# An attention kernel of token-level ladders: queries and keys updated together, split between VectorE and GpSimd

### What is the reference?

```python
xn = layernorm(x) ; xn = layernorm(xn) * gamma + beta
q, k, v = heads(xn @ Wq), heads(xn @ Wk), heads(xn @ Wv)
alpha = sigmoid(heads(xn @ Wa + ba))
k = k / max(norm(k), 1e-12)
S = a_t[..., None] * S + k_t[..., None] * v_t[..., None, :]   # for each token
o_t = einsum('bhji,bhj->bhi', S, q_t)
x = x + layernorm(out @ Wo + layernorm(x))
x = x + layernorm(experts(x) + shared(x))
```

### What does the change do?

The attention half is rewritten. Queries and keys of a pair lie beside each other in one tensor Z, so that one instruction updates both; VectorE makes it for the first pair, and GpSimd for the second from level 2 on. Level products are made head by head, with 64 rows each, and a level 0 makes the diagonal. Key norms come from squares in the other orientation and a small product (item "s"), the second-time projections "n" and "m" are gone. Outputs and states of a half are made in the half that follows (phase "p" is the second half of the group before). Normalizations are applied by ScalarE, and the square roots for them are made by GpSimd. The core of the diff:

```diff
+            BESIDE = {(0, 0): [("r", "p0"), ("r", "p1"), ("w", "p0")],
+                      (0, 1): [("w", "p1"), ("kv", "p")],
+                      (0, 2): [("k", 2), ("q", 2), ("a", 2)],
+                      (0, 3): [("f", "p"), ("k", 3)],
+                      (0, 4): [("s", 1), ("q", 3), ("a", 3)],
+                      (0, 5): [("o", 0), ("v", 0)],
+                      (0, 6): [("o", 1), ("v", 1)],
+                      (0, 7): [("t", 0), ("v", 2), ("v", 3)],
+                      (1, 0): [("r", "a0"), ("r", "a1"), ("w", "a0")],
+                      (1, 1): [("w", "a1"), ("kv", "a")],
+                      (1, 2): [("k", 4), ("a", 4)],
+                      (1, 3): [("f", "a"), ("a", 5)],
+                      (1, 4): [("q", 4), ("k", 5)],
+                      (1, 5): [("q", 5), ("s", 2)],
+                      (1, 6): [("x", 0)],
+                      (1, 7): [("l", 0)]}
...
+            def scale_halves(engine, p, sz):
+                z = halves(p, sz)
+                return engine.tensor_tensor(z, z, run_products(p, sz).unsqueeze(3).broadcast_to([P, 2, GT // sz // 2, sz]), ALU.mult)
...
+                            for t in range(NT):
+                                for b in range(0, P, CB if l < BLOCKS else 2 * sz):
+                                    for h in range(2):
+                                        if l == 0:
+                                            cols = slice(t * P + b, t * P + b + CB)
+                                            out = bank[b:b + CB, h, (i * NT + t) * CB:(i * NT + t + 1) * CB]
+                                            last = nc.tensor.matmul(out, keys(p, h, cols), Q0[h * DH:(h + 1) * DH, i, cols], start=True, stop=True)
+                                        elif l < BLOCKS:
+                                            cols, n = slice(t * P + b, t * P + b + CB), CB // 2
+                                            out = bank[b:b + CB, h, (i * NT + t) * n:(i * NT + t + 1) * n]
...
+                        for c, l in STEPS:
+                            if l > 1:
+                                pool.wait_ge(s.lv_done, lv(c, l, 1))
+                                if c:
+                                    pool.wait_ge(s.t_ready, l - 1)
+                                scale_halves(nc.gpsimd, 2 * c + 1, LEVELS[l]).then_inc(s.up_pool, 1)
+                            if (c, l) == (0, 1):
+                                roots(pool, link, COMING, s.in_stat, s.in_root)
+                            elif (c, l) == (0, 3):
+                                one_run(2)
+                            elif (c, l) == (0, 4):
+                                key_norms(1)
+                            elif (c, l) == (0, 5):
+                                one_run(3)
+                            elif (c, l) == (0, 7):
+                                gate_products(1)
+                            elif (c, l) == (1, 0) and not final:
+                                input_remainder(pool, s, 1 - hf)
+                            elif (c, l) == (1, 1) and not first:
+                                roots(pool, link, ATTENDED, s.out_stat, s.out_root)
+                            elif (c, l) == (1, 2) and not first:
+                                pool.wait_ge(s.normed, 1)
+                                nc.gpsimd.tensor_tensor(group_of(X, g - 1), group_of(X, g - 1), OSUM[:, :, :], ALU.add).then_inc(s.x_new, 1)
+                            elif (c, l) == (1, 4) and not first:
+                                roots(pool, link, FED, s.x2_stat, s.x2_root)
+                            elif (c, l) == (1, 5) and not final:
+                                one_run(NP_)
                         if not final:
+                            one_run(NP_ + 1)
+                            gate_products(2)
+                            key_norms(2)
...
+                        for c, l in STEPS:
+                            if l:
+                                for i in range(2 if l == 1 else 1):
+                                    update(c, l, i)
+                            if l < BLOCKS:
+                                merge(c, l)
```

More of the change, by code:

```diff
@@ L48 @@
 CB = 32
-BANK = {l: 1 - l % 2 for l in range(1, len(LEVELS))}
+NL = len(LEVELS)
+ZW = GT + P // 2
+MASK_AT = {1: CB}
+for l in range(2, BLOCKS):
+    MASK_AT[l] = MASK_AT[l - 1] + 2 * NT * (CB // 2 // LEVELS[l - 1])
+NMASK = MASK_AT[BLOCKS - 1] + 2 * NT * (CB // 2 // LEVELS[BLOCKS - 1])
+HEADS_OUT = [(4 * c + 2 * b, 4 * c + (1 if b else 3)) for c in range(2) for b in range(2)]
+LOADED = 7 + 2 * NP_
 T_AT = {2: 0, 4: 256, 8: 384, 16: 448, 32: 480, 64: 496, 128: 504}
@@ L284, in split3, with output_tiles @@
             return nc.tensor.matmul(out, wh, xh, start=False, stop=True)
-        def output_product(s, bank):
-            for t in range(NT):
+        def output_tiles(s, bank, tiles):
+            for t in tiles:
                 for p in range(NP_):
@@ L291, in output_product @@
                                             start=(p == 0), stop=(p == NP_ - 1))
-            last.then_inc(s.wo_done, 1)
+            if tiles[-1] == NT - 1:
+                last.then_inc(s.wo_done, 1)
         def add_residual(v, s, bank, slot):
@@ L382, in build @@
             V = sbuf(att, "V", [P, NT, H * DH])
-            AT = sbuf(att, "AT", [P, 2, NT * 2, P])
+            AT = sbuf(att, "AT", [P, 2, 2, NT, P])
+            AC = sbuf(att, "AC", [P, 2, 2, 2, NT, CB])
             KTOK = sbuf(att, "KTOK", [P, 2, NT, P])
[L385 to L388, removed]
+            S = sbuf(att, "S", [P, NP_, 2 * NT + 1, DH])
@@ new lines, in build, with statistics, roots @@
+            PLAIN = {COMING: 0, ATTENDED: 2, FED: 3}
+            TWICE = 1
+            def statistics(link, lane, src, done):
+                for t in range(NT):
+                    last = nc.vector.bn_stats(STA[:, lane, t, :], src(t))
+                link(last)
+                for t in range(NT):
+                    last = nc.vector.bn_aggr(MVA[:, lane, t, :], STA[:, lane, t, :])
+                last.then_inc(done, 1)
+            def roots(pool, link, lane, stats, done):
+                pool.wait_ge(stats, 1)
+                mean, var = MVA[:, lane, :, 0], MVA[:, lane, :, 1]
+                at, n = PLAIN[lane], 2 if lane == COMING else 1
+                rs, nb = RSA[:, at:at + n, :], NBA[:, at:at + n, :]
+                if n == 2:
+                    nc.gpsimd.tensor_scalar(VAR[:, 1, :], var, 1 + LN_EPS, LN_EPS * LN_EPS, ALU.mult, ALU.add)
+                link(nc.gpsimd.tensor_scalar(VAR[:, 0, :], var, LN_EPS, None, ALU.add))
+                nc.gpsimd.tensor_tensor(rs, VAR[:, 0:n, :], HALF[:, 0:n * NT].rearrange("p (n t) -> p n t", t=NT), ALU.pow)
+                link(nc.gpsimd.tensor_scalar(nb, mean.unsqueeze(1).broadcast_to([P, n, NT]), -1.0, None, ALU.mult))
+                nc.gpsimd.tensor_tensor(nb, nb, rs, ALU.mult).then_inc(done, 1)
@@ L392, in take_input, with apply @@
+            def apply(row, src, dst):
+                for t in range(NT):
+                    last = nc.scalar.activation(dst(t), src(t), ACT.Identity, scale=RSA[:, row, t:t + 1], bias=NBA[:, row, t:t + 1])
+                return last
             def take_input(act, s, got, slot):
@@ L484, in attention_block @@
+            TAILING = [("r", "b0"), ("r", "b1"), ("w", "b0"), ("w", "b1"), ("kv", "b"), ("f", "b")]
+            STEPS = [(c, l) for c in range(2) for l in range(NL)]
             def attention_block(g, hf, start=False, first=False, final=False):
                 s, other = A[hf], A[1 - hf]
-                left_out = lambda it: first and it[0] in "xl" or final and (it in NEXT or it[0] == "t") or start and it not in NEXT
-                items = [it for it in sum(FIRST, []) + BETWEEN + sum(SECOND, []) + END if not left_out(it)]
@@ L500, in attention_block @@
-                mg = lambda c, l, i: (c * (BLOCKS - 1) + l - 1) * 2 + i + 1
-                pl = lambda c, l, i: (c * (NL - BLOCKS) + l - BLOCKS) * 2 + i + 1
+                phases = ([] if first else ["p"]) + ["a"] + (["b"] if final else [])
+                half_of = lambda ph: 0 if ph == "a" else 1
+                parity = lambda ph: 1 - hf if ph == "p" else hf
+                kv_tiles = lambda ph: NT if parity(ph) == 0 else NT - 1
+                nth = lambda ph: phases.index(ph)
+                before = lambda ph: sum(2 * kv_tiles(q) for q in phases[:nth(ph)])
@@ new lines, in attention_block, with wanted @@
+                s_at = lambda ph, t, i: before(ph) + 2 * t + i + 1
+                def wanted(it):
+                    kind, n = it
+                    coming = kind in "kqa" and n >= NP_ or it == ("s", 2)
+                    if start:
+                        return coming
+                    of_before = kind in "xlo" or kind in ("r", "w", "kv", "f") and n[0] == "p"
+                    return not (first and of_before or final and (coming or kind == "t"))
```

(179 more changed lines are left out.)

609 lines of the change are left out of this document (237 added, 372 removed).

### Where does the old version spend its time?

One profiled execution on the slowest core, in us unless ns is written; L12 is line 12 of the kernel. 1 busy time (PEld: TensorE's weight loads), 2 busy tenths in 40 slices (PEclk: granted clock), 3 DMA queues, 4 the chain that ended last, 5 costly groups with the idle time before them and its releaser, 6 DMA issues. The chain is left out here.

```text
span 1830.7 us, 47434 instructions
## 1 busy us (share of the span) xinstructions
PE 1505.6 (82%) x18608; PEld 1137.3 (62%) x18608; DVE 1374.0 (75%) x3266; ACT 948.8 (52%) x1944; POOL 1053.5 (58%) x954
## 2 busy tenths in 40 slices
PE   3787877877878787788777778777799999999997
PEld 2565656655656565665556656556567777777775
DVE  3988978778797897878779698787866566655664
ACT  3455444554545545354454445544356666566664
POOL 3656545554465554555556456454457667666675
PEclk9889988988988989898899899897899999999999
DMA  6000000000000000000000000000000000000000
GB/s 183 3 2 2 2 2 2 2 1 2 2 2 2 2 2 2 2 2 2 2 2 2 2 2 1 2 3 1 1 6 7 12 6 11 6 6 11 6 7 18
DMA packets 17549, 15.23 MB, mean 8 GB/s; under 512 B 2672, under 2 KB 14816, under 8 KB 17376
## 3 DMA queue, kind: packets, MB, share of 16 engines
q1 hardware_dynamic: 17376, 12.59, 2.4%
HBM read 8.39 MB, written 4.19 MB: 7 GB/s over the span
## 5 line engine op out<-in xcount | busy, mean ns | idle before, releaser
L1319 POOL TENSOR_TENSOR HGL<-HG,HGH 128x512 fp32r<-128x512 f32 x224 | 289.8, 1298 | 175.3 <-ACT HGH L1264 171.6
L1016 POOL TENSOR_TENSOR Q<-Q,TT 128x512 f32<-128x512 f32 x160 | 212.8, 1330 | 240.3 <-PE L L566 180.8
L914 DVE TENSOR_TENSOR K<-K,TT 128x256 f32<-128x256 f32 x384 | 274.7, 720 | 60.9 <-PE L L566 36.7
L566 PE MATMUL L<-Q,K 128*32 128x32 f32 x10240 | 150.2, 209 | 107.6 <-DVE Q L1016 47.0
L566 PEld LDWEIGHTS L<-Q,K 128*32 128x32 f32 x10240 | 122.1, 121 | 186.5 <-issue 64.9
L1355 DVE TENSOR_TENSOR TU<-SG,U 128x512 f32<-128x512 f32 x176 | 119.8, 681 | 146.4 <-PE U L284 80.4
L816 POOL TENSOR_TENSOR RN<-N,HALF 128x8 f32<-128x8 f32 x64 | 109.0, 1721 | 172.4 <-POOLq L503 172.4
L1271 ACT ACTIVATE SG<-G 128x512 f32<-128x512 f32 x224 | 133.1, 594 | 116.3 <-PE G L284 116.3
L571 PE MATMUL L<-Q,K 128*32 128x64 f32 (+1 forms) x1536 | 124.9, 257 | 66.6 <-DVE Q L1016 47.9
L1020 POOL TENSOR_TENSOR Q<-Q,AL 128x1024 f32<-128x1024 f32 x63 | 164.6, 2623 | 21.5 <-ACT AL L685 21.5
L1264 ACT ACTIVATE HGH<-HG 128x512 fp32r<-128x512 f32 x224 | 140.8, 629 | 60.8 <-DVE HG L1359 56.5
(11 more groups left out here) (184 smaller groups left out, 3903.3 us busy)
## 6 DMA issues: line engine op xcount, KB each, us to landing
out<-X SPq DMA_DIRECT2D x16, 256.0 KB, 2.3
GUR<-in_L_ffn_w_gate SPq DMA_DIRECT2D x1, 704.0 KB, 18.1
GUR<-in_L_ffn_w_up SPq DMA_DIRECT2D x1, 704.0 KB, 6.0
WD<-in_L_ffn_w_down SPq DMA_DIRECT2D x1, 704.0 KB, 5.4
X<-in_L_attn_x SPq DMA_DIRECT2D x1, 256.0 KB, 2.8
Q<-in_L_attn_Wq SPq DMA_DIRECT2D x1, 256.0 KB, 3.0
Q<-in_L_attn_Wk SPq DMA_DIRECT2D x1, 256.0 KB, 3.7
Q<-in_L_attn_Wv SPq DMA_DIRECT2D x1, 256.0 KB, 4.0
```

The source lines that it names most:

```text
L566: last = nc.tensor.matmul(L[i][b:b + CB, at + t * CB:at + (t + 1) * CB], k[:, b:b + CB], q[:, :, b:b + CB].rearrange("p h (m two s) -> p h ...
L914: nc.vector.tensor_tensor(k, k, t, ALU.mult).then_inc(s.k_up, 1)
L1016: return engine.tensor_tensor(q, q, t, ALU.mult)
L1319: nc.gpsimd.tensor_tensor(HGL[0:rows, n % RING, :], HG[0:rows, n % RING, :], HGH[0:rows, n % RING, :].bitcast(F32), ALU.subtract).then_inc ...
```

### How long did it take before?

| | before |
|---|---|
| median of the runs | 1834.37 us |
| the profiled execution's own time, and its span | 1832.86 us, 1830.7 us |
| TensorE products busy | 1505.6 us (82%), 18608 |
| TensorE weight loads busy | 1137.3 us (62%) |
| VectorE busy | 1374.0 us (75%), 3266 |
| ScalarE busy | 948.8 us (52%), 1944 |
| GpSimd busy | 1053.5 us (58%), 954 |
| TensorE's granted clock, mean | 0.92 |

### Did it help?

The kernel now needs 5.5% more time.

With the change the kernel takes 1934.8 us (median of four runs, 1931.9 to 1937.3), before 1834.3 us: the ratio is 1.0548, 95% interval 1.052 to 1.0577. It is slower by 100 us.

A forecast was written before the change was run, and what follows sets the result against it. The ladder of level products and updates, mostly on VectorE, was taken as the bound. Halves of 27 and 26 us, 9 tail, 6 waits give 68.5 us a group, 6.5 less, times 15.5 is 100 us: 1735 us, range 1675 to 1815.

The forecast's parts named there:

- the sum: Attention group: two halves, tail, and waits with block change add to 68.5 us, 6.5 less; times 15.5 is 100 us.
- about 27 us for the first half, 26 for the second up to its last level: Attention group without its tail: forecast times of its two halves, before waits and block change.
- the 9 for the end: Group's end: GpSimd's update, first run, gate products and power stand alone after the last level, about 9 us.
- the 6 for waits: Attention group: 6 us allowed for waits and block change.
- way to slower: Attention group: split products at full record price and GpSimd late make it 77 us, 1865 in all; slower 0.13.
- VectorE leaves the path: Attention group: joint updates and dropped passes cut VectorE from 61 to about 25 us, so it no longer sets time.
- TensorE stays near 57 to 62 us a group: Attention group: projections saved against split level products, level zero and key squares added leave TensorE's time near 57 to 62 us.
- Eight projections of three products: TensorE, per attention group: 24 products of up to 0.52 us go, saving some 10 us.
- The split: Level products by head plus level zero: about 1730 records instead of 736, at most 12 us more TensorE time a group.
- The products for the key squares: TensorE, per attention group: 16 added products cost about 4 us.
- GpSimd late at each level: Slower case's second half: GpSimd's 12 updates of 1.32 us, expected hidden behind products, delay each level; slower 0.13.
- The group before: Attention group in the old kernel: taken as 75 us, since the 150 us stretch holds two.

### Why was the prediction wrong?

The prediction was 1735 us (1675 to 1815), faster; measured were 1934.8 us, slower. The main cause of the 100 us of slowdown is GpSimd's work behind the last level of each group, with TensorE idle: with that work moved to VectorE and one level earlier, the kernel took 1837.7 us, the time of before. The gain that should have stood against it didn't come because the level products, split by head, take more than twice the instructions, 1472 records a group for 736, and 256 more for the level 0: with the second head's products left out the changed kernel took 1721.6 us, and with the split alone put into the kernel before, that kernel took 1948.2 us instead of 1837.4, a loss of like size.

- The step that failed is the sum: "about 27 us for the first half, 26 for the second up to its last level", 53 us for a group without its end. Two groups in turn took 73.1 and 73.6 us there, of which TensorE was busy for about 62. They could not have taken 53: the same text had TensorE busy for 57 to 62 us a group, and a stretch can't be shorter than the busy time of an engine that works in it. With 62 us in place of 53, the 9 for the end and the 6 for waits, the sum is 77 us, the size that the text had kept for its way to slower.
- The remaining 5 us of the 82.5 measured are waits that the text sized too small: 6 us a group, measured 11.2 us besides the ends. The text had no term for TensorE's waits for instructions inside the groups: the pauses without a releaser are 15.7 us in two groups, 3.7 before. They took back 12 of the 16 us that the shorter ladder had won.
- VectorE leaves the path, from 61 to about 25 us a group: right. It is busy for 26.5 us, and TensorE's waits for others' results fell from 22.7 to 6.7 us in two groups.
- TensorE stays near 57 to 62 us a group: right in size, 62.0 us, but by terms that were off and offset each other. Eight projections of three products less were put at some 10 us; as the records overlap, they were worth about 6.4 us a group (24 products at 1.59 us for six). The split was put at "at most 12 us more"; the level products' busy time rose by 4.7 us a group (34.4 to 43.8 us in two), so that bound held for busy time. The products for the key squares, put at about 4 us, took 4.5. By its own terms the text could have come to 65.5 us (59.5 less 10, 12 and 4 more).
- In the kernel before, the split alone brought 736 records more and cost 6.6 us a group (14 groups of 83.4 us for 76.8), waits included.
- About 9 us of GpSimd alone at the end of a group: right in kind and size. In a turn of two groups TensorE stood idle for 10.8 and 7.3 us there. Before, the same kind of work lay beside projections by token and the second half's outputs, and the idle ends were 4.1 and 0.3 us. The prediction had put those 9 us into its sum.
- GpSimd late at each level, one half of the text's way to slower, did not happen: with all updates on VectorE the kernel took 1877.3 us, but a group between its ends took 75.0 us and not less than 73.6, and the gain lay at the ends, which fell to 2.6 and 5.5 us.
- The group before was taken as 75 us; it measured 76.8 us (a turn of 153.6 us), which is small beside the rest.

What stays open: the span outside the 14 groups from one transpose of the next group's input to the next is 23.5 us longer than before, and it stayed so with the end's work moved. It lies mainly in the last group, which takes 81.3 us (1280.27 to 1361.52) where it took 65.1; 5.3 us of that are the outputs of its second half, left to make behind its last level, 14.4 us where it had 9.1 us before. The rest of it was not tried. No run held the granted clock, which fell from 0.89 to 0.81 in a turn of two groups; but over the runs the time doesn't go with it: 0.83 with the end's work moved (75.9 us a group), 0.78 with one head's products (69.3 us), 0.91 with the split alone in the kernel before (83.4 us).

That the pauses are waits for the loading of instructions is shown by the trace: all 60 of them from 200 to 1100 us end 1.2 to 1.9 us after a packet of 16384 bytes has landed on the instruction queue, and so do all 48 with the split alone in the kernel before. That queue moved 4.57 MB where it was 2.44, and the pauses almost vanish when half of the short products are left out (1.9 us in 900 us for 52.1). Why a packet doesn't come earlier is not shown. The Trainium skill, "Runtime: NRT & Kernel Launch", section "Instruction fetch mechanics", says that instructions come in blocks of 256 (16 KiB) while the last ones run, and that a taken branch to a target outside the current two pages makes the engine wait for a load; the packet size agrees, and so do the 3.9 us between GpSimd's end and the first product where the loop jumps, against 0.35 us where it doesn't. The section also says that the rate of issue hides the loading: here it doesn't, by the 15.7 us in two groups.

### What carries over to other kernels?

When an engine is taken off the path, the next bound is the busy time of the engine beside it: write the floor of each stretch first, and don't put a stretch below it. Take an engine's time for a run of products from start to start, not from the length of one record. Work that comes behind the last step of a block with a barrier is paid in full, even if its engine is idle half the time, so put it beside an earlier step. Splitting small products in two is no free change of form: count TensorE's instructions, as each has a price that its columns don't show, in busy time (4.7 us a group here) and in waits for their loading (up to 7.9 us a group here).

### What did the runs show of the hardware?

- Halving the columns of a 32-bit product, 32 to 16, and its rows, 128 to 64, made a record only little cheaper: 64 records took 0.76 us, 128 took 1.31 us. The Trainium skill, "TensorEngine Tiling (Array Packing)", section "Instruction Overhead", advises against taking the tiling from a dimension that is already small; these numbers agree: half the size in both brought 11.9 ns a record down to 10.2.
- TensorE paused for up to 2.4 us within runs of short products that wait for no data. All 60 pauses of 0.5 us or more without a releaser, from 200 to 1100 us, end 1.2 to 1.9 us after a 16384-byte packet landed on the instruction queue; there are 246 to 253 of TensorE's product and weight-load records to a packet in the six kernels run.
- From 593.0 to 620.3 us, behind a pause of 2.4 us (590.6 to 593.0) and through the idle end (603.6 to 614.4), the granted clock stood at 0.50, which is the 1.2 GHz level: eight transpose records took 1.97 us there, and 1.09 us at 1.00 in the middle of the group that followed.
- GpSimd's power took 2.93 us for 16 numbers a partition and 1.71 us for eight.
